# Every second load of the down projection moved from SyncE's queue to GpSimd's

## The chip, the cores and the metric

One Trainium2 chip; the same program runs on its 8 cores, each on its own 2048 tokens, and no core waits for another. The metric is the device time of the slowest core in microseconds.

## The reference

A transformer layer on x of 4 x 4096 x 2048: attention with 16 heads and one shared key and value head, a residual and a layer norm, then a gated feed-forward block with 8192 hidden units, a residual and a layer norm.

```python
x = _layernorm(x + _L0_attn_ref(x, L0_attn_Wq, L0_attn_Wk, L0_attn_Wv, L0_attn_Wo), axis=-1)
x = _layernorm(x + _L0_ffn_ref(x, L0_ffn_w_gate, L0_ffn_w_up, L0_ffn_w_down), axis=-1)

def _L0_ffn_ref(x, w_gate, w_up, w_down):
    gate = jnp.einsum('bsd,hd->bsh', x, w_gate)
    up = jnp.einsum('bsd,hd->bsh', x, w_up)
    gated = jax.nn.silu(gate) * up
    return jnp.einsum('bsh,dh->bsd', gated, w_down)
```

## The kernel before

Each core has 2048 tokens of its own and the keys and values of all 4096 tokens of its batch entry. The program is written out by hand, engine by engine: a recorder keeps one list of operations and semaphore waits for each of TensorE, ScalarE, VectorE, SyncE (SP) and GpSimd (POOL), and each engine works through its list in order. A DMA is issued by the engine in whose list it stands, and a wait in that list holds all that follows it there.

Four stages run one after the other: projections to K, V and Q (phA), attention with the output projection and the first layer norm (phBC), gate and up projections with the product written to HBM as gat_hbm in bf16 (phD1, to 4416 us), and the down projection with the second layer norm (phD2, from 4422 us to the end). The change is in phD2.

In phD2 the output is cut into 8 column blocks of 256 (dc), and the tokens into 8 groups of 256 (tc2), each of two tiles of 128. For a tile, 64 matmuls of 128x256 accumulate over the 8192 hidden units (L799). The weight block of dc (wd, 4 MB as bf16, read as float32 and cast on the way) lies in one half of RA, `wd_sb(dc % 2)`. The activations of a group (4 MB, 128 partitions x 64 runs of 512 B) lie in one half of RB, `gat_sb(par_g)`. Even dc go through the groups upwards and odd ones downwards, so the first group of each dc but the first finds its data in place (`reuse`). That makes 57 loads of gat_hbm (L765), counted by `gl`; their buffer is `gl % 2`.

What orders the loads: SP issues each gat load after `s_down`, the count of finished tiles, has reached `(pos_g - 1) * 2` (L763), where pos_g is the number of the load's group in the whole stage; that is, when all groups up to the one before the previous are done. POOL loads wd for dc from 2 on at the beginning of the pass for dc (L749 to L754), after tile `(dc - 1) * 16`; wd for 0 and 1 come earlier, in phD1 (L641, L644). In phD2 SP issues nothing but the gat loads, and POOL nothing but the six wd loads. ScalarE issues the small transfers: tiles of the residual (y1f_hbm, L787), partial rows of the result out to r2_hbm (L818), and in the last dc those rows back in (L830) and the output (L884). VectorE adds the residual to each tile (L812, in the last dc L835). TensorE waits for a tile's wd, for its gat load, and for a free accumulator among six (L792 to L794).

Each wait is on a count, so a list can be read by itself: for POOL it is the order in which the code below appends to it.

Of the kernel before, what the change touches and what calls it, by code (L numbers as in the profile page):

```python
# [90 lines left out]
def build(upto="full", debug=False):  # L91
# [28 lines left out]
    with ExitStack() as ctx:  # L120
# [21 lines left out]

        r = Rec()
        _emit(r, upto, debug, dict(
            xt_h=xt_h, xn_h=xn_h, wq_h=wq_h, wk_h=wk_h, wv_h=wv_h, wo_h=wo_h,
            wg_h=wg_h, wu_h=wu_h, wd_h=wd_h, id_h=id_h,
# [32 lines left out]
def _emit(r, upto, debug, t):  # L179
# [102 lines left out]
    for c in range(NHC):  # L282
# [61 lines left out]
        if c >= 8:  # L344
            if c == 8:
                r.w("tensor", "d_wq", 16)
            for f in range(DT):
                gq = (c - 8) * DT + f
# [397 lines left out]
    for dc, tci, tc2, reuse in sched:  # L746
        pos_g = dc * 8 + tci
# [7 lines left out]
        if not reuse:  # L755
            gl = len(gat_loads)
            par_g = gl % 2
            if gl < 2:
                r.w("sync", "d_gw0", 16 * 8 * 16)
                r.w("sync", "d_gw1", 16 * 8 * 16)  # L760
                r.w("sync", "sD1_g", 32)
            else:
                r.w("sync", "s_down", (pos_g - 1) * 2)  # L763
            r.do("sync",
                 (lambda tc2=tc2, par_g=par_g: (lambda e: e.dma_start(  # L765
                     AP(RB, par_g * 16384,
                        [[32768, 128], [256, 64], [1, 256]]),
                     AP(gat_hbm, tc2 * HTN * 32768,
                        [[256, 128], [32768, 64], [1, 256]]))))(),
                 "d_gr%d" % par_g, 16)  # L770
            gat_loads.append((par_g, gl // 2 + 1))
        par_g, grcnt = gat_loads[-1]
# [151 lines left out]
    return regroup(tile_pm(xT), 16, 16, 256)  # L924

# [31 lines left out]
```

How the kernel before makes its waits and increments, by code:

```python
    def replay(self, eng, e, sems, nc=None):  # L54
        cur = None
        for item in self.ops[eng]:
            if item[0] == "w":
                e.wait_ge(sems[item[1]], item[2])
            elif item[0] == "s":
                if nc is not None:
                    if cur is not None:
                        nc.leave_named_scope(cur[0], cur[1], False)
                    sid, _ = nc.enter_named_scope(item[1], False)
                    cur = (item[1], sid)
            else:
                _, fn, sem, amt = item
                ins = fn(e)
                if sem is not None:
                    ins.then_inc(sems[sem], amt)
        if cur is not None and nc is not None:
            nc.leave_named_scope(cur[0], cur[1], False)
```

## Time and profile before

| | us |
|---|---|
| time before, median of 2 runs | 6423.3 (6291.9 and 6554.7) |
| profiled execution, time | 5960.9 |
| its span, slowest core (core 2) | 5959.3 |
| spans of the 8 cores | 5877.2 to 5959.3 |
| TensorE matmuls busy | 4931.8 (83%) |
| ScalarE busy | 1368.3 (23%) |
| VectorE busy | 711.0 (12%) |
| GpSimd busy | 135.1 (2%) |
| down projection and second norm | 4422 to the end |

Shares are of the span of one execution, taken on its slowest core. Issuing a DMA isn't counted as busy on SP and ScalarE; on POOL it is, for the time in which POOL makes the transfer's descriptors. A DMA shows up three times: as an instruction on the queue of the engine that issues it (SPq, POOLq, ACTq), as the time from its issue to its landing, and as the releaser of whoever waited for it. q1 is SP's queue, q10 ScalarE's, q0 POOL's.

### The profile page before, as it was taken

Reading aid. Unit: us, or ns where it says so; the run is one execution under the profiler, and the core shown is the slowest. Engines: PE = TensorE matmul, PEld = TensorE weight load, DVE = VectorE, ACT = ScalarE, POOL = GpSimd, SP = SyncE. Lnnn points to the kernel's source line nnn. Section 1 sums busy time; section 2 is a strip of 40 time slices with the busy share of each in tenths; the row PEclk is TensorE's granted clock in tenths of the full one; section 3 lists DMA queues with packets and bytes.
Section 4 is the critical chain, followed back from the end, with each engine's and each line's share of the span. In section 5 each row is a group of like instructions: output and inputs, shape, how many; then the busy total and the mean of one; then the engine's idle time right before and its main releaser. Section 6 shows DMA issues by size and latency. Waiting matters only on the chain.

```text
span 5959.3 us, 65288 instructions; the slowest of 8 cores (5877.2 to 5959.3 us)
## 1 busy us (share of the span) xinstructions
PE 4931.8 (83%) x27328; PEld 2518.2 (42%) x27328; DVE 711.0 (12%) x1027; ACT 1368.3 (23%) x1514; POOL 135.1 (2%) x255
## 2 busy tenths in 40 slices
PE   3999988997998899579999979999977666667761
PEld 2862242224224222434444434444446555556651
DVE  0211112112111211200000000000000000000011
ACT  0026636663663666100000000000000000000012
POOL 0000010001001000100000000000000000000000
PEclk9999999998999999799999989999998888888886
DMA  8110032006003200742323242322237787878793
GB/s 134 29 33 1 1 66 77 1 1 142 0 1 66 77 1 0 152 65 49 64 43 64 52 77 49 64 45 62 64 90 207 226 221 202 208 207 212 224 287 135
DMA packets 290287, 550.59 MB, mean 92 GB/s; under 512 B 48848, under 2 KB 145104, under 8 KB 270288
## 3 DMA queue, kind: packets, MB, share of 16 engines
q1 hardware_dynamic: 218144, 304.15, 17.8%
q0 software_dynamic: 23984, 177.23, 16.8%
q10 hardware_dynamic: 47872, 65.03, 3.5%
q8 instruction: 224, 3.67, 0.3%
q14 instruction: 63, 0.52, 0.0%
HBM read 608.21 MB, written 90.18 MB: 117 GB/s over the span
## 4 chain that ended last, share of the span: by engine, by line
PE 63%; DMA 22%; SPq 7%; ACT 3%; DVE 2%; issue 2%; another core or an unknown queue 1%; ACTq 1%; POOL 0%; DVEq 0%; POOLq 0%
DMA RB<-gat_hbm 13%; PE stB L672 11%; PE stA L663 10%; PE sr L431 9%; PE ho L423 8%; SPq L701 7%; PE stA L469 5%; PE stB L469 4%; DMA gat_hbm<-RE 3%; PE ho L799 3%; PE sr L799 3%; DMA RC<-r_hbm 2%; DMA RC<-wo_h 2%; PE stA L353 2%; PE stB L353 2%
## 5 line engine op out<-in xcount | busy, mean ns | idle before, releaser
L672 PE MATMUL stB<-RB,RC 128*128 128x512 bf16 x4096 | 933.6, 381 | 108.7 <-DVE RE L691 108.7
L663 PE MATMUL stA<-RB,RD 128*128 128x512 bf16 x4096 | 930.0, 380 | 49.9 <-ACT RE L682 33.8
L672 PEld LDWEIGHTS stB<-RB,RC 128*128 128x128 bf16 x4096 | 400.4, 98 | 605.0 <-issue 133.4
L663 PEld LDWEIGHTS stA<-RB,RD 128*128 128x128 bf16 x4096 | 399.0, 98 | 529.5 <-issue 55.8
L486 ACT ACTIVATE PTB<-stA 128x1024 bf16<-128x1024 f32 x512 | 524.0, 1023 | 409.3 <-PE stA L469 409.2
L423 PE MATMUL ho<-PTB,RE 128*128 128x512 bf16 x2048 | 613.7, 381 | 0.0
L431 PE MATMUL sr<-PTB,ONE 128*1 128x512 bf16 x2048 | 609.2, 379 | 0.0
L486 ACT ACTIVATE PTB<-stB 128x1024 bf16<-128x1024 f32 x512 | 523.7, 1023 | 185.6 <-PE stB L469 185.6
L682 ACT ACTIVATE RE<-stA 128x512 f32<-128x512 f32 x256 | 152.7, 597 | 1729.8 <-PE stA L663 1437.3
L799 PE MATMUL ho<-RA,RB 128*128 128x256 bf16 x2816 | 335.7, 285 | 181.0 <-DMA RB<-gat_hbm 167.9
L799 PE MATMUL sr<-RA,RB 128*128 128x256 bf16 x2688 | 318.6, 284 | 141.0 <-DMA RB<-gat_hbm 141.0
L469 PE MATMUL stA<-RB,RE 128*128 128x512 bf16 x1024 | 310.9, 385 | 113.0 <-ACT PTB L486 109.6
L799 PEld LDWEIGHTS ho<-RA,RB 128*128 128x128 bf16 x2816 | 286.4, 102 | 228.6 <-issue 184.4
L691 DVE TENSOR_TENSOR RE<-RE,stB 128x512 bf16<-128x512 f32 x256 | 173.3, 687 | 1740.4 <-PE stB L672 1128.1
L844 ACT ACTIVATE PTB<-RC 128x2048 bf16<-128x2048 f32 x16 | 30.6, 1910 | 1460.8 <-DMA RC<-r_hbm 1460.8
L799 PEld LDWEIGHTS sr<-RA,RB 128*128 128x128 bf16 x2688 | 272.8, 102 | 185.5 <-issue 144.3
L495 DVE RECIPROCAL RA<-sr 1x512 f32<-1x512 f32 x64 | 214.1, 3346 | 1129.3 <-PE sr L431 1129.3
L423 PEld LDWEIGHTS ho<-PTB,RE 128*128 128x128 bf16 x2048 | 185.4, 98 | 301.6 <-issue 106.3
L469 PE MATMUL stB<-RB,RE 128*128 128x512 bf16 x1024 | 310.5, 385 | 0.0
L799 PE MATMUL stA<-RA,RB 128*128 128x256 bf16 x1344 | 171.7, 295 | 139.6 <-DMA RB<-gat_hbm 128.5
L431 PEld LDWEIGHTS sr<-PTB,ONE 128*1 128x1 bf16 x2048 | 87.8, 81 | 436.5 <-issue 436.5
L799 PEld LDWEIGHTS stA<-RA,RB 128*128 128x128 bf16 x1344 | 141.5, 106 | 168.1 <-issue 142.3
(79 smaller groups left out, 2183.0 us busy)
## 6 DMA issues: line engine op xcount, KB each, us to landing
RC<-wo_h POOLq DMA_DIRECT2D x32, 1024.0 KB, 10.0
RD<-wg_h POOLq DMA_DIRECT2D x32, 1024.0 KB, 9.1
RC<-wu_h POOLq DMA_DIRECT2D x32, 1024.0 KB, 14.2
gat_hbm<-RE SPq DMA_DIRECT2D x256, 128.0 KB, 13.1
RA<-wd_h POOLq DMA_DIRECT2D x8, 4096.0 KB, 33.5
RC<-xt_h POOLq DMA_DIRECT2D x16, 1024.0 KB, 10.1
RA<-xn_h POOLq DMA_DIRECT2D x128, 128.0 KB, 4.7
y1f_hbm<-RA SPq DMA_DIRECT2D x16, 1024.0 KB, 9.6
```

What stands on the lines that cost most here:

```text
L353: (lambda i=i, f=f, par=par, qb=qb: (lambda e: e.matmul(qb[:, 0:256], RA[:, i * 2048 + f * 128: i * 2048 + (f + 1) * 128], xt_ap(par, i * ...
L423: (lambda tt=tt, sl=sl, sub=sub, hob=hob: (lambda e: e.matmul(hob[:, :], vN(tt * 128, (tt + 1) * 128), PTB[:, sl * 1024 + sub * 512: sl * ...
L431: (lambda tt=tt, sl=sl, sub=sub, srb=srb: (lambda e: e.matmul(srb[0:1, :], ONE[:, :], PTB[:, sl * 1024 + sub * 512: sl * 1024 + (sub + 1) ...
L469: (lambda tt=tt, h=h, qc=qc, stb=stb, sub=sub: (lambda e: e.matmul(stb[:, sub * 512:(sub + 1) * 512], kT(tt * 128, (tt + 1) * 128), RB[:, ...
L486: (lambda gp=gp, stb=stb: (lambda e: e.activation(PTB[:, (gp % 3) * 1024:(gp % 3 + 1) * 1024], stb[:, :], AF.Exp, scale=SCALE)))(),
L495: (lambda idx=idx: (lambda e: e.reciprocal(rcp_ap(idx % 2), (sr0, sr1)[idx % 2][0:1, :])))(),
L663: (lambda i=i, j=j, g=g, tc=tc, gb_off=gb_off: (lambda e: e.matmul(stA[:, gb_off:gb_off + 512], wg_ap(g % 2, i * 256 + j * 128, i * 256 + ...
L672: (lambda i=i, j=j, g=g, tc=tc, gb_off=gb_off: (lambda e: e.matmul(stB[:, gb_off:gb_off + 512], wu_ap(g % 2, i * 256 + j * 128, i * 256 + ...
L682: (lambda tc=tc, gb_off=gb_off: (lambda e: e.activation(silu_ap(tc % 2), stA[:, gb_off:gb_off + 512], AF.Silu)))(),
L691: (lambda j=j, tc=tc, gb_off=gb_off: (lambda e: e.tensor_tensor(gstage_ap(j, tc * 512, (tc + 1) * 512), silu_ap(tc % 2), stB[:, gb_off:gb_ ...
L701: (lambda g=g, tc2=tc2: (lambda e: e.dma_start(AP(gat_hbm, (tc2 * HTN + 2 * g) * 32768, [[256, 128], [32768, 2], [1, 256]]), AP(RE, tc2 * ...
L799: (lambda e: e.matmul(db, gat_sb(par_g, ht * 256 + tsub * 128, ht * 256 + (tsub + 1) * 128), wd_sb(dc % 2, ht * 256, (ht + 1) * 256), star ...
```

## The change

gat loads with odd `gl` are issued from POOL's list instead of SP's, with their waits. Data, buffers, semaphores and the values waited for are the same, and so is all else. In POOL's list a gat load of dc stands behind the wd load of dc and ahead of that of dc + 1.

```diff
@@ -755,13 +755,14 @@
         if not reuse:
             gl = len(gat_loads)
             par_g = gl % 2
+            gq = "sync" if par_g == 0 else "gpsimd"
             if gl < 2:
-                r.w("sync", "d_gw0", 16 * 8 * 16)
-                r.w("sync", "d_gw1", 16 * 8 * 16)
-                r.w("sync", "sD1_g", 32)
+                r.w(gq, "d_gw0", 16 * 8 * 16)
+                r.w(gq, "d_gw1", 16 * 8 * 16)
+                r.w(gq, "sD1_g", 32)
             else:
-                r.w("sync", "s_down", (pos_g - 1) * 2)
-            r.do("sync",
+                r.w(gq, "s_down", (pos_g - 1) * 2)
+            r.do(gq,
                  (lambda tc2=tc2, par_g=par_g: (lambda e: e.dma_start(
                      AP(RB, par_g * 16384,
                         [[32768, 128], [256, 64], [1, 256]]),
```

## Rows read from the trace of the kernel before

**Rows 1.** The page, section 2: busy tenths in 40 slices of the span.
```profile
PE   3999988997998899579999979999977666667761
DMA  8110032006003200742323242322237787878793
```

**Rows 2.** Waits of TensorE from 4416 us on: us in total, times, longest.
```profile
PE ho L799 <- DMA RB<-gat_hbm: 167.9, 12, 35.6
PE sr L799 <- DMA RB<-gat_hbm: 141.0, 13, 35.9
PE stA L799 <- DMA RB<-gat_hbm: 128.5, 10, 35.3
PE ho L799 <- DVE RC L835: 13.1, 2, 7.0
```

**Rows 3.** The chain that ended last, from 4416 us on: shares by line.
```profile
by line: DMA RB<-gat_hbm 49.5%; PE ho L799 10.3%; PE sr L799 10.3%; DMA RC<-r_hbm 9.5%; PE stA L799 5.3%; PE stB L799 4.1%; ACT PTB L844 2.1%; ACT PTB L850 2.1%; issue 1.8%; DVE RD L878 1.4%; DVE RD L872 0.7%; ACTq L787 0.4%; ACTq L884 0.3%
```

**Rows 4.** Timeline of TensorE: start, us, instructions, idle time before and releaser.
```profile
4758.16 15.80 PE L799 MATMUL ho<-RA,RB 128*128 128x256 bf16 x128 [4.50 <-DMA RB<-gat_hbm]
4773.80 14.14 PE L799 MATMUL sr<-RA,RB 128*128 128x256 bf16 x128
4822.55 9.26 PE L799 MATMUL stA<-RA,RB 128*128 128x256 bf16 x64 [34.61 <-DMA RB<-gat_hbm]
```

**Rows 5.** Single loads of L765: SP's instruction (ns, start) and time to landing.
```profile
DMA to landing us min/median/max: 22.4/29.6/36.8
...
L765 SPq DMA_DIRECT2D RB<-gat_hbm x1: 674/674/674, 4838.9 to 4838.9; - x1
...
L765 SPq DMA_DIRECT2D RB<-gat_hbm x1: 4734/4734/4734, 4852.9 to 4852.9; - x1
...
DMA to landing us min/median/max: 22.9/22.9/22.9
...
L765 SPq DMA_DIRECT2D RB<-gat_hbm x1: 30999/30999/30999, 4788.1 to 4788.1; - x1
```

**Rows 6.** Long pieces of the chain in order of time: start, us, what.
```profile
4596.16 46.27 DMA RB<-gat_hbm
...
4739.84 18.09 DMA RB<-gat_hbm
4774.10 48.21 DMA RB<-gat_hbm
4838.93 22.16 DMA RB<-gat_hbm
```

**Rows 7.** POOL's groups of instructions: busy us, mean ns of one.
```profile
L453 POOL DMA_DIRECT2D RA<-xn_h x128 | 68.9, 539 | 1977.5 <-DVE RA L523 1971.2 <-issue 6.2
...
L751 POOL DMA_DIRECT2D RA<-wd_h x6 | 3.2, 529 | 1176.9 <-PE sr L799 471.7 <-PE ho L799 354.4 <-PE stB L799 350.8
```

**Rows 8.** Timeline of POOL: first and last of the six wd loads.
```profile
4596.57 0.53 POOL L751 DMA_DIRECT2D RA<-wd_h  x1 [291.24 <-PE sr L799]
...
5484.90 0.53 POOL L751 DMA_DIRECT2D RA<-wd_h  x1 [173.27 <-PE stB L799]
```

**Rows 9.** DMA queues, 4600 to 5600 us: packets, MB, share of 16 engines.
```profile
q1 hardware_dynamic: 81807, 166.27, 58.3%
```

**Rows 10.** DMA queues, 4596 to 4632 us, and the landing of its wd load.
```profile
q0 software_dynamic: 144, 4.19, 61.5%
q1 hardware_dynamic: 948, 1.94, 23.0%
...
DMA to landing us min/median/max: 31.0/31.0/31.0
```

**Rows 11.** The page, sections 3 and 6: POOL's queue, and its smallest load.
```profile
q0 software_dynamic: 23984, 177.23, 16.8%
...
RA<-xn_h POOLq DMA_DIRECT2D x128, 128.0 KB, 4.7
```

**Rows 12.** Windows, beside one gat load alone: busy, PEclk, DMA share, GB/s.
```profile
4462.00:4474.00 12.00, 12.00 (x112) 10.76 (x111) 0.42 (x1) 0.00 (x0) 0.00 (x0) 1.00 0.97 265
```

## The prediction

> **What bounds the kernel now.** I read the page's 40 slices first. In the first 29 or so slices TensorE's digit is mostly 8 or 9 with DMA idle or low, and in the last eleven, the down projection, it drops to 6 and 7 while DMA goes to 7 to 9 [rows 1]. The edit touches only that last stage, from 4422 us to the end, so its price has to be read there. The waits of TensorE in this stage say what ends its idle time: 35 waits for a DMA into RB (the activations that the down projection reads), 437 us in all; the rest are a few waits for VectorE in the last tiles, the longest row of them 13 us [rows 2]. The chain of waits of the stage agrees: half of it is that DMA [rows 3]. So the stage is set by the landing of the gat loads, and neither by matmuls nor by the weight load of the next column block (no row has TensorE waiting for wd).
>
> The order of time shows how. Call the work on one load (two tiles, 128 matmuls) a group. It takes 14.0 us back to back and 15.6 us after an idle stretch, since its first matmuls then run slower [rows 4]. A buffer is refilled only when its group is done, so loads come in pairs. Load A goes out when TensorE finishes its last group on hand; 14 us later, one group on, load B goes out; A lands; its group runs; B has landed by then; at the end of A's group the next A goes out. The cycle is A's landing time plus one group, and TensorE idles only before A. A row of 8 groups (one dc) has seven loads, because its first group reuses the buffer of the row before: A in places 1, 3, 5, 7 and B in 2, 4, 6.
>
> The loads one by one give four prices [rows 5, 6]. An A with nothing behind it (place 7) lands in 18.1 us there and in 18.6 in the mean of six. An A that has a B issued 14 us into it takes 22.2 us there, 22.6 in the mean of fifteen (19.7 to 24.8). A B takes 22.9 us and lands about 2 us before it is wanted. The A in place 1 takes 48.2 us, 48.6 in the mean of six: with it goes the 4 MB load of wd, issued by POOL at the same moment [rows 8]. That is 26 us of delay in each of six rows, 156 us in all.
>
> **The change part by part.** The counter of loads gl runs 0 to 56. Odd gl go from SP's queue to POOL's: 28 of 57. In row dc the load in place tci has gl = 7 dc + tci, so in row 0 and in the odd rows POOL issues the Bs (4 + 4 x 3 = 16), and in rows 2, 4 and 6 the As (3 x 4 = 12). Same bytes, same waits. Buffer 1 is POOL's, buffer 0 SP's.
>
> *Issue time.* SP's own queue had 0.67 us for a load, and 4.7 us (31 us beside wd) when another was still going [rows 5]; nothing else stands on SP behind them but the next load, so taking that away frees nothing. On POOL an issue that writes 128 runs of memory takes 0.53 us, whether a run has 1 KB (xn) or 32 KB (wd) [rows 7]. A gat load has 128 x 64 = 8192 runs of 512 B, and no row of this trace shows POOL with that many. Bounds: if the 0.53 us is fixed, nothing is added; if it is all per run, 64 x 0.53 = 34 us. A load moves for at least 14.7 us (q1's 58.3% of 1000 us over 166.27/4.19 = 39.7 loads [rows 9]), and writing runs beside moving, so anything up to about 19 us is covered by the transfer. The durations don't move between 1 KB and 32 KB runs, which says nothing on the count; I take the covered case, price 0, since it holds over more than half of the span between the ends, and keep 34 us for the range. POOL has nothing else in this stage but wd.
>
> *Two queues instead of one.* Until now B stood behind A in one queue; now the engines share. When B goes out, A alone would need 4.6 us more, about 3 of them moving. If A is SP's and B POOL's it gets one turn in three by bytes: 9 us instead of 3, landing at 14 + 9 + 2 = 25, 2.4 over 22.6. If A is POOL's it gets two thirds: 20.5, 2.1 under. Places with an A so interrupted: 4 in row 0 and 3 in each of four odd rows, 16, at +2.4 is +38; 3 in each of three even rows, 9, at -2.1 is -19. Together **+19 us**. With equal turns all 25 land near 22: -15. With B taking nothing from A (18.6) it would be 25 x -4.0 = -100; that end belongs to a rival below.
>
> *The start.* Loads 0 and 1 go out together and land after 22.4 and 36.8 us in one queue [rows 5]. In two queues they share from the start, so load 0 lands near 37, and group 0 starts late: **+14 us**, once.
>
> *What wd is queued behind.* POOL works in order. wd for row dc+1 used to be issued when row dc began; now it stands in program order behind POOL's last load of row dc. In the odd rows that is place 6, in the even ones place 7. (a) Behind place 7 (three times). With that load issued at 0: it lands near 21, group 7 ends at 36.5, wd follows it in the same queue and lands near 45 (16 us until engines come free, some 29 of its own). The next row's group 0 is 8.5 us late; SP's place 1, issued at 36.5, is held 8.5 us by wd and lands at 64; group 1 ends at 79.5, place 2 (POOL, issued at 60.5) lands at 81.5. Group 2 starts at 81.5. Before: 18.6 + 15.5 + 48.6 + 15.5 = 98.2. Gain 17 each, -51. (b) Behind place 6 (three times): wd moves when place 7 goes out on SP, with some 24 us left, and delays it as it delayed place 1 until now; nothing changes but which wait shows it, +-2. If wd never got out of the way, (a) is 0. Together **-50 us**.
>
> Sum: +19 + 14 - 50 = -17. The profiled execution has a span of 5959.3 us and a time of 5960.9, so 5944. The two runs shown, 6291.9 and 6554.7, median 6423.3, stand 331 and 594 above it. The one profile shown doesn't say why, and I carry the difference of 17 over unscaled, as this stage runs at the pace of DMA: **6406 us on the scale of the time before**.
>
> **The rivals.** *Slower: POOL's writing of runs sets the pace.* At 34 us a load lands after 36. In an even row each of four As costs 36 + 15.5: 206 us. In an odd row B gates instead: 15.5 + 3 x 51.5 + 14 = 184. wd behind place 7 goes out at 34, lands at 65, 13 after it is wanted: even row 219. A pair of rows is 403 against 2 x 177.7 (the distance of wd issues, five between the first and the last [rows 8]), +48; three pairs +144. Row 0 is 4 x 51.5 = 206 against 174 (4422.7 to 4596.6), +32. Row 7 has no wd beside it and loses up to 184 - 155 = 29, part of which its last tiles hide: +15. In all +191, so 6152, or 6614. It decides from a landing of about 33 us, a writing time of 31; beyond, each us costs 27. For it: 8192 runs are 64 times anything POOL issues here. Against: 34 is the dearest reading of the row. *Faster: the interrupted A is freed.* In one queue B costs A 4.0 us; if that came from B's runs being made in the same place and not from the moving, two queues give it back: -100 - 50 + 14 = -136, so 5825, or 6287. For it: SP's issue of B is held for 4.7 us exactly then [rows 5]. Against: DMA's share is already 0.97 while A moves alone [rows 12]. *No effect:* engines and bytes are the same, 5961. The Trainium skill would say this one (same page, section Issuing engines are not separate DMA queues: spreading issue over engines saves only issue time). The same page's fit for POOL's queue (2.0 us + bytes / 436 GB/s) gives an estimate of 11.6 us for a load; in even rows it would take 11 us off each A, beyond the faster rival, but this trace has 31 us for wd's 4.19 MB on that queue.
>
> **How the numbers follow.** Forecast, writing covered and the time within 5890 to 6060 of the profile's scale: 0.45. Writing partly uncovered, still within 2%: 0.10. Slower rival and beyond: 0.28. Faster rival: 0.17. 2%, about what a measurement of this kernel can tell, is 119 us. So faster 0.17, same 0.55, slower 0.28. The likeliest case's own range is 6350 to 6520. The whole one has to hold 6287 and 6614, and, because runs of one kernel here lie up to 594 us apart from its profile, also a time measured near the profile's scale: 5900 to 6640.
>
> **What would show it.** POOL's rows for L765: about 0.5 us each confirms the first price, over 20 refutes it. The landing of POOL's loads: under 25 in even rows; 36 means the slower rival. SP's As beside a B: 25 forecast, 19 the faster rival. wd should be issued some 0.5 us behind a gat load, place 1 of row 3, 5, 7 should land in under 30 us instead of 48, and place 7 of odd rows in over 40 instead of 19. If waits before stB or ho name RA (wd), step (a) is dearer than I have it. The prediction falls if POOL cannot write 8192 runs within a transfer.

## The result and the profile after

The kernel after takes 5965.7 us in the median of 43 runs, the one before 6078.0 us in the median of 42. The ratio after to before is **0.9962, 95% interval 0.9943 to 0.9981**: 0.4% faster, some 23 us, within the 2% that count as the same. (Some executions run with one die's cores at a lower clock, some up to 10% longer; the ratios leave them out and the medians don't, the two runs shown ahead of the prediction lie as far up as these do, and where a profile has such cores, the means below that name four cores are of the other die.) The profiled execution took 5921.1 us.

The page has nearly the same picture as before [rows 1]: in the last eleven slices, but for the first and the last, TensorE stands at 6 to 8, where it had 6 and 7, and DMA at 7 and 8.

```profile
PE   3999988997998899677999989999987877676761
DMA  8110033006002400624232233232227878887883
```

The waits of TensorE in the down projection, from 4400 us on (in total, times, longest), answer to [rows 2]: 356 us for gat loads instead of 437, now in 38 waits, and three waits for wd, 26 us, that did not exist. (Both are the slowest core's. In the mean of the eight cores it is 349 instead of 406, and 28 us for wd.)

```profile
PE ho L800 <- DMA RB<-gat_hbm: 158.4, 14, 41.3
PE sr L800 <- DMA RB<-gat_hbm: 106.0, 12, 23.4
PE stA L800 <- DMA RB<-gat_hbm: 91.8, 12, 21.3
...
PE sr L800 <- DMA RA<-wd_h: 10.1, 1, 10.1
PE stA L800 <- DMA RA<-wd_h: 9.2, 1, 9.2
PE ho L800 <- DMA RA<-wd_h: 6.5, 1, 6.5
```

POOL's timeline at the end of row 2 (start, us, issue) shows what was not in the trace before: 2.75 us for a load of 8192 runs, against 0.53 for 128 [rows 7], and wd right behind it.

```profile
4884.99 2.75 POOL L766 DMA_DIRECT2D RB<-gat_hbm  x1 [38.75 <-PE ho L800]
4887.73 0.58 POOL L751 DMA_DIRECT2D RA<-wd_h  x1
```

Single loads of L766 in the order of time (issue in ns, start; time to landing): POOL's place 7 of row 2, ahead of that wd; SP's place 1 of row 3; SP's place 7 of row 3, with the next wd under way. They answer to [rows 5, 6], where place 1 took 48 us and place 7 took 18.

```profile
L766 POOL DMA_DIRECT2D RB<-gat_hbm x1: 2748/2748/2748, 4885.0 to 4885.0; - x1
...
DMA to landing us min/median/max: 22.2/22.2/22.2
...
L766 SPq DMA_DIRECT2D RB<-gat_hbm x1: 674/674/674, 4924.3 to 4924.3; - x1
...
DMA to landing us min/median/max: 25.9/25.9/25.9
...
L766 SPq DMA_DIRECT2D RB<-gat_hbm x1: 675/675/675, 5036.3 to 5036.3; - x1
...
DMA to landing us min/median/max: 47.8/47.8/47.8
```

The three numbers were expected as "under 25", "under 30" and "over 40". POOL's queue in the page, in place of [rows 11]: 53104 - 23984 = 29120 packets more, 1040 for each of 28 loads, 1024 of data, so 4 KB each, as taken.

```profile
q0 software_dynamic: 53104, 294.67, 23.7%
```

For small differences I use a measure that every profile gives eight times: the *stage*, from a core's first matmul of the down projection to the end of its span, and the *rows*, from one row's first matmul to the next's, as means over the cores, in us. All are worked out from the timelines of TensorE (row 7 reaches to the end). The stage differs by up to 55 us between the cores of one profile, so a difference of two means of eight is uncertain by 7 to 9 us (its standard error).

| kernel | stage | rows 0 to 7 |
|---|---|---|
| before | 1495 | 145, 179, 175, 173, 174, 175, 174, 301 |
| after | 1460 | 146, 165, 164, 175, 167, 176, 167, 300 |

So the stage is 35 us shorter; its first matmul comes 11 us later (4428 against 4418). Together that is 24, which agrees with the ratio's 23.

### The profile page after: what moved, and what is told of

Read it like the earlier page. It is cut to its first block, busy times and chain, and to the rows that moved or that the text cites. A ratio compares the mean times of both kernels' runs of the same rounds, so it can differ in the third digit from the quotient of the medians.

```text
span 5919.5 us, 65260 instructions; the slowest of 8 cores (5864.1 to 5919.5 us)
## 1 busy us (share of the span) xinstructions
PE 4948.5 (84%) x27328; PEld 2524.0 (43%) x27328; DVE 711.0 (12%) x1027; ACT 1368.2 (23%) x1514; POOL 212.5 (4%) x283
## 3 DMA queue, kind: packets, MB, share of 16 engines
q0 software_dynamic: 53104, 294.67, 23.7%
## 4 chain that ended last, share of the span: by engine, by line
PE 63%; DMA 22%; SPq 6%; ACT 3%; DVE 2%; issue 2%; another core or an unknown queue 1%; ACTq 1%; POOL 0%; DVEq 0%; POOLq 0%
PE stB L672 12%; DMA RB<-gat_hbm 11%; PE stA L663 10%; PE sr L431 9%; PE ho L423 8%; SPq L701 6%; PE stA L469 5%; PE stB L469 4%; DMA gat_hbm<-RE 3%; PE sr L800 3%; PE ho L800 3%; DMA RC<-r_hbm 3%; DMA RC<-wo_h 2%; PE stA L353 2%; PE stB L353 2%
## 6 DMA issues: line engine op xcount, KB each, us to landing
RB<-gat_hbm POOLq DMA_DIRECT2D x28, 4096.0 KB, 22.6
RC<-wo_h POOLq DMA_DIRECT2D x32, 1024.0 KB, 10.1
```

## The experiments

**Is the gain the later wd, or the second queue?** Four kernels. `b_wdlate` is the kernel before with only this:

```diff
-            r.w("gpsimd", "s_down", (dc - 1) * 16)
+            r.w("gpsimd", "s_down", dc * 16 - (6 if dc % 2 == 0 else 4))
```

> All gat loads stay on SP, as before; only the wait of the six wd loads is raised, so that POOL issues wd when the changed kernel does (with place 6 of an odd row, with place 7 of an even one). Theory W (the gain is the later issue of wd, the second queue gives nothing): the down projection, from its first matmul to the end of the span, falls from 1495 us (mean of the cores before) to about 1450 to 1465, time 0.6% below before, and wd no longer stands beside place 1 of a whole row. Theory Q (the gain is the second queue): no change, 1490 to 1500, ratio 1.00.

Stage 1481, 14 us less than before, which is less than two standard errors: neither theory. The load issued with wd is held as much as ever, only in another place. Place 7 of row 2 and its wd:

```profile
L765 SPq DMA_DIRECT2D RB<-gat_hbm x1: 674/674/674, 4870.9 to 4870.9; - x1
...
DMA to landing us min/median/max: 46.0/46.0/46.0
...
L751 POOL DMA_DIRECT2D RA<-wd_h x1: 528/528/528, 4871.3 to 4871.3; - x1
...
DMA to landing us min/median/max: 33.0/33.0/33.0
```

`a_wdearly` is the kernel after with wd back at the head of a row:

```diff
-        if tci == 0 and dc >= 2:
-            r.w("gpsimd", "s_down", (dc - 1) * 16)
+        if tci == 0 and 1 <= dc < 7:
+            r.w("gpsimd", "s_down", dc * 16)
...
-                     wd_sb(dc % 2, 0, 16384),
+                     wd_sb(dn % 2, 0, 16384),
```

> The changed kernel with its two queues, but wd for the next row is put ahead of the row's gat loads in POOL's list, so that it goes out when it did before. Theory W: the stage is back at 1490 to 1500 us from the first matmul, the first matmul is 10 us later than before, so the time is 0.2% above before. Theory Q: it stays at 1455 to 1465, time 0.4% below before, as the changed kernel.

Ratio 1.012 (1.009 to 1.015), stage 1544: 49 us *worse* than before, where I had 0. In odd rows SP's place 1 now waits for wd and then shares with POOL's place 2, which stands behind wd: 58.5 us against 48.2 [rows 6]. In even rows place 1 is POOL's and stands behind wd itself: 52 to 53 us on the same core.

```profile
L766 SPq DMA_DIRECT2D RB<-gat_hbm x1: 674/674/674, 4609.8 to 4609.8; - x1
...
DMA to landing us min/median/max: 58.5/58.5/58.5
```

The other two price wd and the two queues apart, by this edit of the kernel before and of the one after:

```diff
-        if tci == 0 and dc >= 2:
-            r.w("gpsimd", "s_down", (dc - 1) * 16)
-            r.do("gpsimd",
...
-            r.w("tensor", "d_wd%d" % (dc % 2), 16 * (dc // 2 + 1))
+            r.w("tensor", "d_wd%d" % (dc % 2), 16)
```

> The kernel before without the wd loads of column blocks 2 to 7 (the blocks of 0 and 1 are used again, so this leaves a part of the computation out). The prediction prices wd at 26 us in each of six rows, 156 us: stage 1339 us, rows 1 to 6 about 150 us each instead of 175. If wd's 24 us of DMA work is only a share of a stage that DMA fills anyway, it is more like six times 24 to 30 us and the loads beside B get no faster; if much of it lies in gaps, it is under 100 us.

> The changed kernel without the wd loads of column blocks 2 to 7 (the same part left out), which leaves the two queues alone. The prediction's sum for them: 19 us for sharing and 14 for the start above the run without wd in one queue. Theory W: start 10 us later, rows within 1 us of that run's. Theory Q: rows 1 to 6 about 5 us shorter each, 30 us less in all than without wd in one queue.

| kernel | ratio to before | stage | rows 0 to 7 |
|---|---|---|---|
| `b_nowd` | 0.974 (0.972 to 0.977) | 1338 | 145, 147, 148, 148, 147, 152, 151, 299 |
| `a_nowd` | 0.978 (0.972 to 0.984) | 1355 | 148, 147, 153, 146, 153, 153, 154, 301 |

wd costs 1495 - 1338 = 157 us in the kernel before (predicted 156) and 1460 - 1355 = 105 in the one after: the new order is worth 52 (predicted 50; a difference of four means, uncertain by some 11). Two queues cost 1355 - 1338 = 17 (predicted 19; uncertain by 9), but not where I had them: the odd rows lie within some 2 us of each other, the even ones are 3 to 6 dearer, 14 us together (uncertain by 3). In `a_nowd`, on its slowest core, SP's places 1 and 3 of rows 1 and 3, then POOL's place 7 of row 2:

```profile
L759 SPq DMA_DIRECT2D RB<-gat_hbm x1: 674/674/674, 4601.2 to 4601.2; - x1
...
DMA to landing us min/median/max: 27.9/27.9/27.9
...
L759 SPq DMA_DIRECT2D RB<-gat_hbm x1: 674/674/674, 4943.4 to 4943.4; - x1
...
DMA to landing us min/median/max: 19.4/19.4/19.4
...
L759 POOL DMA_DIRECT2D RB<-gat_hbm x1: 2748/2748/2748, 4872.0 to 4872.0; - x1
...
DMA to landing us min/median/max: 20.2/20.2/20.2
```

The same place 1 of row 1 on core 0, and POOL's B 14.5 us behind it:

```profile
L759 SPq DMA_DIRECT2D RB<-gat_hbm x1: 674/674/674, 4586.6 to 4586.6; - x1
...
DMA to landing us min/median/max: 17.9/17.9/17.9
...
L759 POOL DMA_DIRECT2D RB<-gat_hbm x1: 2748/2748/2748, 4601.1 to 4601.1; - x1
```

So POOL's B delays an A of SP in some pairs and not in others: place 1 of row 1 lands in 27.9 and 25.2 us on two cores and in 17.9 to 19.7 on six. Of the 56 pairs of rows 1, 3 and 5, over the eight cores, with B less than 15 us behind A, 32 As land within 20 us and nine take over 24.5. The mean of all 72 As of these places is 20.8 us, against 20.9 with one queue (`b_nowd`). What decides which pair is delayed isn't shown.

In even rows A is POOL's. From the end of the tile that A waits for to A's first matmul it takes 22.6 us beside a B, against 21.2 in `b_nowd`, and 21.7 against 21.2 in place 7 (means over the cores). That makes 3 x 1.4 + 0.5 = 4.7 us a row, as much as the three even rows are dearer in the mean. Of each, 0.5 is a later start: POOL's instruction begins 0.65 us after the tile's end, SP's 0.14. The rest, beside a B, is a later landing, 21.7 us against 20.8.

**Must wd stand behind a gat load in its own queue?** Both failed readings point there: the changed kernel gains where wd follows a gat load in POOL's queue. `a_place7` sends only place 7 to POOL, with a semaphore of its own; POOL's list has wd next:

```diff
-            gq = "sync" if par_g == 0 else "gpsimd"
+            gq = "gpsimd" if tci == 7 and 1 <= dc <= 6 else "sync"
+            gk = 2 if gq == "gpsimd" else par_g
```

> Only the load in place 7 of rows 1 to 6 goes to POOL's queue (6 of 57), so that wd follows a gat load in every row, and never shares with one in another queue but the next row's place 1. No load has a B beside it in the other queue, and the start is as before. Theory F (what gains is that wd stands behind a gat load in the same queue; one shielded row gains the predicted 17 us, the sharing of the two queues costs 18, the start 11): stage 1495 - 6 x 17 = 1393 us, time 1.7% below before, place 7 lands in 19 to 23 us, place 1 in 24 to 27, wd's wait 6 to 10 us. Rival L (the gain is only that wd goes out later in the row): like the kernel with wd late in one queue, 1481 us, 0.2% below.

> The kernel with place 7 alone on POOL once more, for an interval of its ratio to the kernel before. Its earlier profile has a stage of 1373 to 1392 us on the undisturbed cores against 1495 before: the ratio should be 1 - 116/5950, about 0.98. If the gain of the stage did not reach the end, it would be 0.995 or more.

**Ratio 0.980 (0.974 to 0.985)** in `a_place7_again`; `a_place7` has no interval. Stage 1379 in the first profile (cores 0 to 3) and 1387 in the second (cores 4 to 7), expected 1393. Core 4 of the second, place 7 of row 2 and the next row's place 1:

```profile
L767 POOL DMA_DIRECT2D RB<-gat_hbm x1: 2780/2780/2780, 4787.3 to 4787.3; - x1
...
DMA to landing us min/median/max: 21.5/21.5/21.5
...
L767 SPq DMA_DIRECT2D RB<-gat_hbm x1: 674/674/674, 4826.5 to 4826.5; - x1
...
DMA to landing us min/median/max: 26.2/26.2/26.2
```

`b_wd7` issues wd at the same point of the row, with place 7 left on SP. It is the kernel before with:

```diff
-            r.w("gpsimd", "s_down", (dc - 1) * 16)
+            r.w("gpsimd", "s_down", dc * 16 - 4)
```

> All gat loads on SP, wd issued by POOL with place 7 of every row. Against the kernel with place 7 on POOL, wd and every gat load are issued at the same times; the only difference is the queue of 6 loads. Theory F (wd must stand behind the gat load in its queue): place 7 lands in 45 to 49 us as before in place 1, stage 1475 to 1495, time within 0.4% of before. Rival T (the time of issue is what gains): 1379 us, 2% below.

Ratio 1.006 (0.998 to 1.015), stage 1512 (cores 4 to 7), 17 over the top of what I expected. Place 7 of row 2 on core 4:

```profile
L765 SPq DMA_DIRECT2D RB<-gat_hbm x1: 682/682/682, 4871.3 to 4871.3; - x1
...
DMA to landing us min/median/max: 43.6/43.6/43.6
```

So with the issue times the same, the queue of six loads is worth some 125 us of stage. `b_shield1` sends place 1 to POOL, with wd behind it, at the old time (wd's old entry in POOL's list is gone); all else is SP's:

```diff
+            gq = "gpsimd" if tci == 1 and 1 <= dc <= 6 else "sync"
...
+        if tci == 1 and 1 <= dc < 7:
+            r.do("gpsimd",
```

> Only place 1 of rows 1 to 6 goes to POOL's queue, with wd right behind it, at the time at which wd went out before. Theory F, with its condition (the next load must go out well after): place 1 lands in 21 to 24 us instead of 48, but place 2, issued by SP 14 us later, meets wd and lands in 42 to 48; it is wanted 24 us after its issue, so the stall only moves, stage 1470 to 1495. Rival (being behind a gat load is enough): 1380 to 1400 us.

Stage 1480. Place 1 is shielded and place 2, 13 us later, pays for it (core 2, row 2):

```profile
L760 POOL DMA_DIRECT2D RB<-gat_hbm x1: 2780/2780/2780, 4733.6 to 4733.6; - x1
...
DMA to landing us min/median/max: 21.6/21.6/21.6
...
L760 SPq DMA_DIRECT2D RB<-gat_hbm x1: 673/673/673, 4746.3 to 4746.3; - x1
...
DMA to landing us min/median/max: 51.3/51.3/51.3
```

Not tried: all gat loads on SP and wd held by a semaphore until place 7 has landed. That would show whether the shared queue is needed or only a way to start wd's transfer later.

**Three more,** each the changed kernel with an edit. `a_allpool`:

```diff
-            gq = "sync" if par_g == 0 else "gpsimd"
+            gq = "gpsimd"
```

> All 57 gat loads and wd in POOL's queue, one queue again. Theory F: no sharing between A and B, start as before (first load in about 22 us), wd behind place 7 in every row: 1393 us like the run with place 7 alone, if a load issued by POOL takes no longer to land. If POOL's 2.76 us of issue delays each A by the 2.1 us more than SP's, 28 As add 59: 1450. Rival L: 1481.

Ratio 0.999 (0.994 to 1.003), stage 1512: both wrong. POOL's timeline shows that it doesn't write a load's runs while another load is moving; most begin 0.3 us after the last has landed, none before, and A and B never overlap.

```profile
4410.47 2.77 POOL L766 DMA_DIRECT2D RB<-gat_hbm  x1 [118.83 <-issue]
4430.89 2.77 POOL L766 DMA_DIRECT2D RB<-gat_hbm  x1 [17.65 <-issue]
4451.24 2.75 POOL L766 DMA_DIRECT2D RB<-gat_hbm  x1 [17.57 <-issue]
```

`a_start` keeps the first two loads of the changed kernel on SP, the second with a semaphore of its own:

```diff
-            gq = "sync" if par_g == 0 else "gpsimd"
+            gq = "sync" if gl < 2 or not (par_g == 1) else "gpsimd"
```

> The changed kernel with its first two loads both on SP, as before. The prediction's step for the start: load 0 lands in 22 us instead of 35, the first matmul is 11 to 14 us earlier, the rest is as in the changed kernel, stage 1460. Rival: the later start is only the end of the stage before; then the first load still takes 35 us.

Ratio 0.989 (0.984 to 0.995). TensorE idles 27 us before its first matmul against 41 in the kernel after (means of the eight cores); stage 1465. The step for the start holds: 14 us.

`a_thirds` gives SP all As and POOL all Bs, and cuts wd in thirds behind the Bs (the first two loads are on SP, and wd's old entry is gone):

```diff
+        if 1 <= dc < 7 and tci in (2, 4, 6):
+            c0, c1 = {2: (0, 5376), 4: (5376, 10752), 6: (10752, 16384)}[tci]
+            r.w("gpsimd", "s_down", (pos_g - 1) * 2)
```

> SP takes the odd places (A), POOL the even ones (B), in every row, and wd for the next row is cut in thirds, each issued behind B in POOL's queue; the first two loads are on SP. Theory F: a third is 8 us of DMA work, of which each cycle has room for some 5, and it stands behind B, before the next A: 3 thirds x 3 to 6 us a row above the 150 us without wd, so rows of 159 to 168, and 16 x 2.4 for B's share of A: stage 1400 to 1450. Rival: small packets of wd beside the next A delay it by the whole third, 8 us each: rows of 174, stage 1480.

Ratio 0.988 (0.983 to 0.993), stage 1438, rows 1 to 6 of 163 to 169 us. Better than the change, worse than one piece behind place 7: the first third stands in the way of the next A, place 3, which lands in 31 us in the mean of the cores; places 5 and 7 land in 23 to 24. Behind place 7 there is room for most of wd.

## Why the prediction was right or wrong

- **What bounds the stage, and the cycle:** right. Taking wd away gave 157 us for the 156 read off six loads.
- **Price 0 for issuing from POOL:** wrong, though small. Writing takes 2.76 us a load, of a bound of 34, so the slower rival is out. It isn't covered where POOL issues the A: TensorE gets its data 1.4 us later beside a B and 0.5 us later alone, 14 us in the three even rows. How much of this is the writing was not separated.
- **Two queues, +19:** measured 17 (uncertain by 9), but the agreement is chance, and this step failed. The turns by bytes (A late beside POOL's B, early beside SP's) gave +2.4 a place in odd and -2.1 in even rows. The runs have nothing for SP's As in the mean (20.8 us against 20.9): a few are as late as reckoned or later, most aren't late at all. POOL's As aren't early but 0.9 us late (21.7 against 20.8). Nearly all of the 17 is the issue from POOL, which I had at 0.
- **The start, +14:** 41 against 27 us of idle, 14. The first matmul itself comes 11 us later in the mean over the cores.
- **wd's place, -50:** 52 (uncertain by 11), and by the mechanism given: on the slowest core POOL's place 7 lands in 22, place 1 behind wd in 24 to 27 (27.5 reckoned), wd is 6.5 to 10.1 us late (8.5 reckoned), and place 7 of odd rows takes 37 to 48. The parts agree less well than the sum. wd's cost by rows, `after` less `a_nowd`, is 18 in row 1, 40 in rows 2 and 3, 37 in 4 and 5, 12 in 6 and 7, where 26, 35, 35 and 9 were reckoned: behind place 6 something is gained in row 1, and the others gain a little less.
- **The sum:** -17 on the profiled time gives 5944; the profile after has 5921 (core to core, spans differ by more than that), the ratio says -23. The step that put the forecast out is the last one, **carrying the difference over to the median of two runs**: 6406 would be 5% above the 6078 that 42 runs of the kernel before give, a slowdown that nothing in the working stands for, and the kernel after is at 5966. The profiled time, 5960.9, was the better base: nineteen of the 42 runs lie from 5912.6 to 5979.5.
- **The chances:** "same" held. The faster rival (B robs A by having its runs made in the same place) isn't borne out: without wd, two queues gain nothing. "No effect" is out by 35 us, 2.3% of the stage. The Trainium skill (DMA: Bandwidth & Descriptors, section Issuing engines are not separate DMA queues) speaks for it. But the queue of six loads alone is worth some 125 us of stage (`b_wd7` against `a_place7`), because here the queue decides who waits behind whom. The prediction had that as one of its three terms; it carries the whole gain.

## What to carry to other kernels

Where transfers fill a stage, ask of each large one which queue it shares and which load is issued just before and just after it. In this kernel wd, 4 MB in packets of 32 KB, held a gat load of another queue (48.2 us in the kernel before, 43.6 in `b_wd7`, 51.3 in `b_shield1`), and let one that stood just ahead of it in its own queue land in 22. So it belongs in the queue of the load ahead of it, at the point where the next load is furthest off. That the packets' size is the reason is argued and not shown, as no run varied it alone. And take a price from several cores and pairs before multiplying it: one core's first pair shows two queues costing an A some 5 us, and the mean of 72 shows nothing.

## What was not expected of the hardware

- POOL writes 8192 runs in 2.76 us and 128 in 0.53: (2760 - 530) / 8064, about 0.28 ns a run more, an estimate from these two points.
- Two loads of 8192 runs don't stand in POOL's queue together (`a_allpool`: the second is written 20.4 us after the first, which landed at 19.7), while wd's 128 runs go in right behind one. What holds the second was not tried apart.
- On SP the second load's instruction is held, but the load starts early enough to land 23 us after issue. Alone, POOL's load takes 20.3 us and SP's 18.6 on the slowest cores of `a_nowd` and `b_nowd`; in the means of the eight cores it is 20.8 and 20.6, for place 7 of the same rows.
